# Graph layers on one core: dense tiles of the next layer put into the last slots of a layer, last blocks three slots apart

**Trace summary.** How to read it: one execution, slowest core, us unless ns; L and a number is a source line. 1 busy time by engine, 2 the same in 40 slices (tenths; PEclk the granted TensorE clock), 3 DMA queues, 4 the chain that set the end, 5 groups by cost and what they waited for, 6 DMA issues and landing times.

```text
span 2869.2 us, 41377 instructions
## 1 busy us (share of the span) xinstructions
PE 2335.2 (81%) x12546; PEld 1893.4 (66%) x12546; DVE 1320.3 (46%) x3055; ACT 1200.5 (42%) x2355; POOL 1682.8 (59%) x1631
## 2 busy tenths in 40 slices
PE   1356688879888758999999778999999673699998
PEld 1145566657666647788788556788787572688887
DVE  4657666667666422232323212222223264476676
ACT  2513454546555423444344123344443151364553
POOL 0177766667666747777677437777777305234344
PEclk8578899999999979999999669999999855799999
DMA  4567998998899969999898559889887674333322
GB/s 150 194 192 215 302 309 289 313 315 308 300 310 322 308 215 330 326 327 331 305 343 289 161 207 327 304 303 319 297 306 262 185 240 138 88 110 104 101 93 47
DMA packets 297888, 708.95 MB, mean 247 GB/s; under 512 B 36031, under 2 KB 151816, under 8 KB 290005
## 3 DMA queue, kind: packets, MB, share of 16 engines
q0 software_dynamic: 123056, 394.64, 41.7%
q1 hardware_dynamic: 172454, 310.22, 31.3%
q10 hardware_dynamic: 2176, 1.63, 0.2%
HBM read 608.89 MB, written 95.15 MB: 245 GB/s over the span
## 4 chain that ended last, share of the span: by engine, by line
PE 47%; issue 5%; DVE 5%; POOL 4%; DMA 2%; ACT 1%; DVEq 0%; POOLq 0%; SPq 0%; ACTq 0%
PE bank L1523 20%; PE bank L1683 5%; PE bank L1420 4%; PE bank L1347 4%; PE bank L1422 3%; PE bank L1361 3%; PE bank L1350 2%; POOL rows L925 2%; PE bank L1661 2%; PE bank L1433 2%; POOL dispatch_dram L962 1%; PE bank L1581 1%; PE bank L1600 1%; DMA h_late<-h_dram 1%; DMA out_dram<-region,numbers 1%
## 5 line engine op out<-in xcount | busy, mean ns | idle before, releaser
L925 POOL DMA_INDIRECT rows<-h_dram,idx_cols x1432 | 1473.7, 1029 | 779.4 <-issue 538.1
L1523 PE MATMUL bank<-a_late,h_late 128*128 128x512 f32 x2400 | 608.1, 403 | 36.2 <-DMA h_late<-h_dram 30.9
L1523 PEld LDWEIGHTS bank<-a_late,h_late 128*128 128x128 f32 x2400 | 449.3, 192 | 139.4 <-issue 50.6
L1420 PE MATMUL bank<-rows,onehot 128*128 128x256 f32 (+1 forms) x1432 | 409.2, 316 | 144.4 <-issue 98.0
L1900 DVE TENSOR_TENSOR agg<-agg,bank 128x256 f32 x358 | 148.9, 416 | 720.5 <-PE bank L1433 717.1
L1420 PEld LDWEIGHTS bank<-rows,onehot 128*128 128x128 f32 x1432 | 287.0, 200 | 167.5 <-issue 155.6
L1108 ACT COPY partial<-bank 128x256 f32<-128x256 f32 (+1 forms) x358 | 133.8, 374 | 599.3 <-PE bank L1422 599.2
L1422 PE MATMUL bank<-rows,onehot 128*128 128x256 f32 x1432 | 378.6, 294 | 0.0
L1884 DVE TENSOR_TENSOR onehot<-iota,rel_cols 128x512 fp32r<-128x512 f32 x358 | 246.0, 688 | 199.7 <-PE bank L1422 189.2
L1161 ACT CAST a_late<-a_late 128x1024 fp32r<-128x1024 uint8 x300 | 303.3, 1049 | 14.6 <-issue 10.4
L1422 PEld LDWEIGHTS bank<-rows,onehot 128*128 128x128 f32 x1432 | 289.6, 202 | 0.2
(11 more groups left out here) (249 smaller groups left out, 3054.5 us busy)
## 6 DMA issues: line engine op xcount, KB each, us to landing
h_late<-h_dram SPq DMA_DIRECT2D x60, 1280.0 KB, 8.0
h_first<-h_dram SPq DMA_DIRECT2D x100, 512.0 KB, 8.5
a_late<-a_dram SPq DMA_DIRECT2D x60, 640.0 KB, 7.9
h_dram<-row_out SPq DMA_DIRECT2D x48, 512.0 KB, 4.7
rows<-h_dram,idx_cols POOLq DMA_INDIRECT x1432
a_dram<-stage SPq DMA_DIRECT2D x12, 1600.0 KB, 7.9
agg<-in_L_ffn_w_dram SPq DMA_DIRECT2D x16, 1024.0 KB, 5.0
a_first<-a_dram SPq DMA_DIRECT2D x100, 128.0 KB, 8.4
```

Source lines behind the costliest of these rows:

```text
L925: pool.indirect_dma_start(row_slot(o)[:, c, 0:2 * D].bitcast(F32), None, h_dram[LAYER_OF[run]], bass.IndirectOffsetOnAxis(ap=idx_cols[:, c ...
L1420: pe.matmul(to[:, 0:width], onehot[:, o % 2, c, :], row_slot(o)[:, c, D:D + width], start=(c == 0), stop=False)
L1523: ins = pe.matmul(bank[per_half * m + w][:, :], h_of(run)[:, q, i, part * D + m * P:part * D + (m + 1) * P], a_of(run)[:, t % A_RING[run], ...
```

**Starting point.**

| what | value |
|---|---|
| profiled execution | 2870.96 us, span 2869.2 us |
| granted TensorE clock, mean | 0.895 |
| TensorE (PE) busy | 2335.2 us, 81% |
| GpSimd (POOL) busy | 1682.8 us, 59% |
| VectorE (DVE) busy | 1320.3 us, 46% |
| ScalarE (ACT) busy | 1200.5 us, 42% |
| HBM traffic over the span | 245 GB/s |

**Task.**

```python
x, src, dst      # x: (6250, 256) float32; 106250 edges, sorted by dst

def gin(h, Wa, ba, Wb, bb):
    agg = h + jax.ops.segment_sum(h[src], dst, num_segments=n)
    hid = jax.nn.relu(agg @ Wa + ba)
    return hid @ Wb + bb

def bn(h, g, b):
    mu = h.mean(axis=0)
    var = h.var(axis=0)
    return (h - mu) * jax.lax.rsqrt(var + BN_EPS) * g + b

h = bn(jax.nn.relu(gin(x, W1a, b1a, W1b, b1b)), g1, be1)
h = bn(jax.nn.relu(gin(h, W2a, b2a, W2b, b2b)), g2, be2)
h = bn(jax.nn.relu(gin(h, W3a, b3a, W3b, b3b)), g3, be3)
x = x + h                      # of layernorm(x)
x = x + ffn(layernorm(x))      # 8 experts
```

**Modification.** Dense tiles of run 2 begin in run 0, from slot 139 on, and those of run 3 in run 2, from slot 87 on: one tile in each slot, then 1, 1, 1 and 5 tiles around the three steps of the last two blocks. The dense work that is left in a run is spread over 85 slots rather than 97. The blocks that start late in a run (from slot 128 of run 0, slot 80 of runs 2 and 3) follow each other by three slots rather than four. The source rows are taken in the order `J_ORDER`, so that a tile's rows are stored before it is due; a load waits for just the blocks that it reads. Rows are stored a slot sooner in SyncE's order, the ring of cast tiles has 6 places rather than 10, and some buffers are moved to make room: the last short block uses banks 4 and 5, as banks 0 to 3 now hold a pass.

```diff
-A_RING = (4, 0, 10, 10)
+A_RING = (4, 0, 6, 6)
 PASS_SLOTS = 25
 DENSE_AT = 34
-DENSE_SLOTS = 97
+DENSE_SLOTS = 85
+BLOCK_SLOTS, LATE_BLOCK_SLOTS, LATE_FROM = 4, 3, (128, 0, 80, 80)
+END_TILES = (1, 1, 1, 5)
+J_ORDER = (2, 3, 0, 1, 4)
...
+def early_from(run):
+    return FLAG_AT + 5 if run == 2 else DENSE_SLOTS + 2
+
+def early_slots(run):
+    if run == 0:
+        return []
+    end = SLOTS_END[before(run)]
+    slots = list(range(early_from(run), end))
+    for k, n in enumerate(END_TILES):
+        slots += [end + k] * n
+    return slots
...
 def tile_slot(run, t):
     if run == 0:
         return DENSE_AT + t * PASS_SLOTS // SRC_TILES
-    return t * DENSE_SLOTS // tiles_of(run)
+    early = len(early_slots(run))
+    return (t - early) * DENSE_SLOTS // (tiles_of(run) - early) if t >= early else -1
 
 def tiles_in(run, s):
-    return [t for t in range(tiles_of(run)) if tile_slot(run, t) == s]
+    tiles = [(run, t) for t in range(tiles_of(run)) if tile_slot(run, t) == s]
+    after = {0: 2, 2: 3}.get(run)
+    if after:
+        tiles += [(after, t) for t, at in enumerate(early_slots(after)) if at == s]
+    return tiles
...
-            s += 4
+            s += BLOCK_SLOTS if s < LATE_FROM[run] else LATE_BLOCK_SLOTS
...
-SLOTS_END = [max(max(PLAN[run]) + 4, slots_of(run) + 2) if PLAN[run] else 0 for run in range(RUNS)]
+    SLOTS_END[_run] = max(max(PLAN[_run]) + 3, slots_of(_run) + 2)
...
-            return short[0], short[1], short_row_out, bank[0:3]
+            return short[0], short[1], short_row_out, (bank[4], bank[5], bank[4])
...
+                if here == run and run > 0:
+                    sp.wait_ge(rows_out, 16 * FULL * run)
+                    sp.wait_ge(short_out, 16 * run)
+                elif run > 0:
+                    blocks, with_short = stored_before(here, range(first, min(first + P * DIGITS, NPAD)))
+                    sp.wait_ge(rows_out, 16 * (FULL * here + blocks))
...
                 pe.wait_ge(added, group_no(run, slots_of(run)))
-                pe.wait_ge(evicted, pass_no(run, passes(run)))
-
-            def finish_layer(run):
-                for step in (mlp_first, mlp_second, mlp_turn):
+            def finish_layer(run, fast=True):
+                for k, step in enumerate((mlp_first, mlp_second, mlp_turn)):
                     step(run, FULL - 1)
                     step(run, FULL)
+                    if fast:
+                        for tile in tiles_in(run, SLOTS_END[run] + k):
+                            dense_tile(*tile)
+                if fast:
+                    for tile in tiles_in(run, SLOTS_END[run] + 3):
+                        dense_tile(*tile)
```

More of the change, by code:

```diff
@@ L165, in unit_place, with before @@
     return q, len(range(q, units_of(0), U_RING[0])) + v // U_RING[2] + 1
+def before(run):
+    return 0 if run == 2 else 2
+def early_from(run):
[8 more added lines that the diff above has]
+    return slots
 def tile_slot(run, t):
@@ L170, in tile_slot, with units_in @@
         return DENSE_AT + t * PASS_SLOTS // SRC_TILES
-    return t * DENSE_SLOTS // tiles_of(run)
+    early = len(early_slots(run))
+    assert early < SRC_TILES
+    return (t - early) * DENSE_SLOTS // (tiles_of(run) - early) if t >= early else -1
 def tiles_in(run, s):
-    return [t for t in range(tiles_of(run)) if tile_slot(run, t) == s]
+    tiles = [(run, t) for t in range(tiles_of(run)) if tile_slot(run, t) == s]
[3 more added lines that the diff above has]
+    return tiles
+def units_in(run, s):
+    units = []
+    if run == 0:
+        if s == DENSE_AT - 2:
+            units += [(0, 0), (0, 1)]
+        units += [(0, u) for u in range(2, units_of(0)) if tile_slot(0, (u - 2) * UNIT[0]) == s]
+    after = {0: 2, 2: 3}.get(run)
+    if after and s == early_from(after) - 2:
+        units += [(after, 0), (after, 1)]
+    for r, t in tiles_in(run, s):
+        if r > 0 and t % UNIT[r] == 0 and 1 <= t // UNIT[r] < units_of(r) - 1:
+            units.append((r, t // UNIT[r] + 1))
+    return units
 def pass_end(run, p):
@@ L218, in plan_blocks, with stored_before @@
     return plan
-PLAN = [plan_blocks(0), {}, plan_blocks(2), plan_blocks(3)]
-ORDER = [list(PLAN[run or 0].values()) + [LAST_BLOCK - 1, LAST_BLOCK] for run in (0, 0, 2, 3)]
-SLOTS_END = [max(max(PLAN[run]) + 4, slots_of(run) + 2) if PLAN[run] else 0 for run in range(RUNS)]
+PLAN, SLOTS_END = [None] * RUNS, [0] * RUNS
+for _run in (0, 2, 3):
+    PLAN[_run] = plan_blocks(_run)
+    SLOTS_END[_run] = max(max(PLAN[_run]) + 3, slots_of(_run) + 2)
+ORDER = [list(PLAN[run].values()) + [LAST_BLOCK - 1, LAST_BLOCK] for run in (0, 0, 2, 3)]
+def stored_before(run, nodes):
+    blocks = [LAG + node // NODES_B for node in nodes]
+    return max(ORDER[run].index(idx) + 1 for idx in blocks if idx != LAST_BLOCK), LAST_BLOCK in blocks
 def turns_before(s):
@@ L261, in gnn_moe_program @@
         slow_rows = placed("slow_rows", [P, ROW_W], F32, ROWS0)
-        slow_onehot = placed("slow_onehot", [P, P], F32, ONEHOT0)
+        SLOW_W = -(-ROW_W // 8) * 8
+        slow_onehot = placed("slow_onehot", [P, P], F32, ROWS0 + SLOW_W)
         A8_0, H_0, A_0 = 0, 2560, 7680
@@ L277, in place @@
             at += words
-            assert at <= ROWS0
+            assert at <= ROWS0 - (DEGS - DEG_FROM)
             return placed(name, shape, dt, at - words)
-        deg_row = place("deg_row", [1, DEGS - DEG_FROM], F32, DEGS - DEG_FROM)
-        deg_full = placed("deg_full", [1, DEGS], F32, 0)
+        DEG0 = ROWS0 - (DEGS - DEG_FROM)
+        assert A_0 + A_RING[2] * PASS_COLS[2] <= DEG0
+        deg_row = placed("deg_row", [1, DEGS - DEG_FROM], F32, DEG0)
+        deg_full = placed("deg_full", [1, DEGS], F32, ROWS0 + SLOW_W + P)
+        assert ROWS0 + SLOW_W + P + DEGS <= REGION
         src_hot = place("src_hot", [P, S_RING, HOT_W], BF16, S_RING * HOT_W // 2)
@@ L301, in gnn_moe_program @@
         below = digit_flat.bitcast(F32)[0:WINDOWS, 0:DENSE_CHUNKS]
-        deg_low = digit_flat.bitcast(F32)[0:DEG_FROM // P, 0:P]
         def a8_of(run):
@@ L381, in gnn_moe_program @@
                    for n, at_byte in enumerate((at_nm, at_fm))]
+        deg_low = nc.alloc_sbuf_tensor_at("deg_low", [DEG_FROM // P, P], F32, offset=at_nm + 4 * 6 * D)
         hid = fm[:, 0:2].rearrange("p a m b -> p (a m b)").rearrange("p (m n) -> p m n", m=HALVES)
@@ L700, in next_degs, with load_unit @@
                     load_degs(run + (n + 2) // NBLOCKS, (n + 2) % NBLOCKS)
-            def load_unit(run, u):
+            def load_unit(here, run, u):
                 q, _ = unit_place(run, u)
                 size, per_pass = UNIT[run], SRC_TILES // UNIT[run]
-                p, j, i = u // per_pass, u % per_pass // (DIGITS // size), u % (DIGITS // size) * size
+                p, nth_j, i = u // per_pass, u % per_pass // (DIGITS // size), u % (DIGITS // size) * size
+                j = J_ORDER[nth_j]
                 sub, subs = PASS_BASE[run][p] // NODES_B, PASS_COLS[run] // NODES_B
-                if run == 0:
-                    sp.wait_ge(a8_out, 16 * (sub + subs))
+                sp.wait_ge(a8_out, 16 * (sub + subs if run == 0 else SUBS))
                 old = (u - U_RING[run] + 1) * size
+                if run == 2 and u < U_RING[run]:
+                    sp.wait_ge(dense_done, tile_no(2, 0))
                 if run > 2 or old > 0:
@@ L715, in load_unit @@
                     sp.wait_ge(dense_done, tile_no(run, old))
+                first = j * P * DIGITS
+                if here == run and run > 0:
[4 more added lines that the diff above has]
+                    sp.wait_ge(rows_out, 16 * (FULL * here + blocks))
+                    if with_short:
+                        sp.wait_ge(short_out, 16 * (here + 1))
                 sp.dma_start(h_of(run)[:, q].bitcast(F32),
-                             h_dram[LAYER_OF[run]][j * P * DIGITS:(j + 1) * P * DIGITS, :].rearrange(
+                             h_dram[LAYER_OF[run]][first:first + P * DIGITS, :].rearrange(
                                  "(c i) d -> c i d", c=P)[:, i:i + size, :]).then_inc(h_in[q], 16)
@@ L722, in _, with finish_rows @@
             general = sp.value_load(general_flag[0:1, 0:1], min_val=0, max_val=1)
+            def finish_rows(run):
+                for k in range(2):
+                    for r, u in units_in(run, SLOTS_END[run] + k):
+                        load_unit(run, r, u)
+                for n in (FULL - 1, FULL):
+                    if run < RUNS - 1:
+                        store_rows(run, n)
+                        if run > 1:
+                            next_degs(run, n)
+                for k in range(2, len(END_TILES)):
+                    for r, u in units_in(run, SLOTS_END[run] + k):
+                        load_unit(run, r, u)
             def zero_fill(e):
@@ L735, in _ @@
                 for s in range(SLOTS_END[0]):
-                    if s - 3 in PLAN[0]:
-                        n = ORDER[0].index(PLAN[0][s - 3])
+                    if s - 2 in PLAN[0]:
```

(73 more changed lines are left out.)

**Effect.** The kernel now needs 1.2% more time.

The change made the kernel slower: 2914.32 us (median of 4, 2905.85 to 2924.35) against 2878.41 us (median of 4, 2877.12 to 2886.67), a ratio of 1.012 with a 95% interval of 1.0082 to 1.0158. The forecast was 2790 us.

A forecast was written before the change was run, and what follows sets the result against it. The prediction took TensorE to pace the middle of runs 2 and 3 and GpSimd their ends, with neither working well between. Savings of 35 (gap), 15 (end) and 40 us (run 3) sum to 90 us, giving 2790 us, range 2745 to 2838.

The forecast's parts named there:

- the sum: Whole kernel: 35 us from the gap between runs 2 and 3, 15 at the end, 40 in run 3, together 90 us saved.
- counted nothing for run 0: Run 0 and its end: no term for the 30.5 us gap after run 0, which has two blocks already.
- the sign of the outcome: Whole kernel: faster by over 0.3% at chance 0.92, within 0.3% at 0.03, slower at 0.05.
- run 3's relief: Run 3's gathers: some 31 tiles (63 us of TensorE) leave, three blocks take back perhaps 15 us; 40 us saved.
- the end: End of run 3: three blocks leave the tail, with a higher clock and reloads beside them; 15 us saved.
- The gap between runs 2 and 3: Three of five blocks go under the gathers; of 63.5 us say 28 us stay, saving 35 us.
- The cap: Run 3: GpSimd's pace, 1.25 us a gather against 1.33, limits the saving over 432 gathers to 35 to 43 us.
- Run 2: counted as nothing: Run 2: hands about 13 tiles to run 0, takes 31 (23 beside gathers) and three blocks more; counted 0 us.
- the idle third of TensorE at the end of run 2: End of run 2's gathers: TensorE idles for a third, so added tiles and blocks fit there, with a clock that no longer drops.
- the clock is higher at this end: End of run 3: a higher clock than between runs 2 and 3, so the same three blocks save 15 us there.
- The strongest way to the other side: Transfers pace the gathers; 44 early tiles before the last blocks add 89 us against 50 saved: 2918 us; slower overall 0.05.
- The gap after run 0: Between run 0 and run 2's gathers: 30.5 us, has two blocks already; no change counted.

**Why the prediction was wrong.**

**The main cause: the store moved ahead by one slot in run 0, which the sum had no term for.** The prediction reckoned with the tails of the runs and counted nothing for run 0, although the earlier store stood in its own account of the change. In the profiles run 0 and its end grew by 65.8 us (1044.7 to 1110.5 us up to the first gather of run 2), more than everything else gained. SyncE works through its list in order: in one instance it issued nothing for 16 us until a block's rows were ready, and then the store and the loads behind it in a burst. At a slot it issues the store of the block begun two slots ago (three before the change), and then the dense loads of that slot, which TensorE needs about two slots later. VectorE finishes those rows in the slot in which the store now stands, so SyncE holds still until that slot has been worked, with the loads behind it: its waits for `row_out` in run 0 went from 160.9 to 308.2 us, and TensorE's waits for the loaded rows `h_first` from 53.4 to 113.8 us.

Put back by one slot, the changed kernel took 2857.12 us instead of 2914.32; put into the old kernel alone, the earlier store took it from 2881.38 to 2936.95 us. Both ways it is 56 to 57 us by the medians (53 and 63 us by the ratios), against a net loss of 36 us: without it the change is 0.65% faster (ratio 0.9935, 0.9912 to 0.9959). So the sign of the outcome is the store's. It is not the whole miss: of the 124 us between forecast and median, 57 us go with the store, and the rest lies mainly in three terms, run 3's relief (40 us forecast, 9.7 found), run 2 (nothing forecast, 26.6 us lost) and the end (15 us forecast, 2.5 found). The old place of the store was no slack; it let SyncE run ahead of VectorE. The Trainium skill, page "DMA: Bandwidth & Descriptors", section "Rules for kernel authors", says to issue a DMA early, to compute, and to wait on its semaphore late. The trace agrees from the other side: with the wait for a block's rows ahead of them, the loads were issued late, and TensorE waited 60.4 us longer for their data.

**The gap between runs 2 and 3: the blocks right, the exact size in part luck.** Three of five blocks were to leave the gap and take 35 us with them. It went from 63.5 to 29.2 us, 34.3 us less. But with the blocks moved and the early tiles of run 3 taken out from beside the gathers, the gap was 37.7 us at a mean granted clock of 0.65, where it is 29.2 us at 1.00 with them. So some 26 us came with the rest of the change, the moved blocks above all, and the last 8.5 us with the tiles and the clock, which the sum did not price.

**Run 3's relief: mechanism right, size wrong.** I let 31 tiles leave run 3 and reckoned 40 us, capped by 1.25 us rather than 1.33 us a gather. The gathers got 9.7 us shorter. The cap was read from windows of 20 us, and it should have been read from what GpSimd waited for in that run. Run 3 of before (1686 to 2260 us) and of after (1743 to 2308 us; total us, times, longest):

```profile
POOL rows L925 <- issue: 126.7, 410, 1.8
...
POOL rows L925 <- PE bank L1422: 21.2, 21, 5.4
```

```profile
POOL rows L1000 <- PE bank L1501: 12.4, 11, 4.2
```

Of the 574 us TensorE held GpSimd up for only 21.2 us; 126.7 us are GpSimd's issue time between gathers and 426 us the gathers themselves, together 1.28 us a gather and not 1.25. So no relief of TensorE could bring more than about 21 us, although TensorE showed as busy without a gap in the window that the cap was read from. After the change the wait is 12.4 us, 9 us less, which is most of the gain. That this floor is GpSimd's own is borne out by two runs: with run 3's tiles thinned out over 97 slots its gathers stayed at 564.6 us, and with 23 tiles given back to run 3 they rose to 586.3 us, as TensorE then made GpSimd wait 32.6 us. Transfers can have stretched the gathers by little: the shortest took 942 ns and the median is 947 ns, so what lies above the median is an estimated 17 us (426 less 432 x 0.947).

**Run 2: counted as nothing, and cost 26.6 us.** I held that the 23 early tiles and three more blocks would fit the idle third of TensorE at the end of run 2. GpSimd's waits for TensorE in run 2's gathers, before and after (total us, times, longest):

```profile
POOL rows L925 <- PE bank L1422: 29.0, 20, 5.6
```

```profile
POOL rows L1000 <- PE bank L1501: 60.2, 38, 4.8
```

By slots (four gathers each), 14.9 us of the loss arose in the first 84 slots (451.0 us before, 465.9 after) and 11.7 us in the last 24 (126.3 and 138.0). With the store put back and the 23 early tiles taken out, the first 84 slots still took 465.9 us, and the last 24 took 124.6; with the tiles in place and the store put back, the last 24 took 128.6, 131.6 and 138.0 us in three profiles. So the moved blocks fitted under the last gathers; the tiles did not quite, and cost 4 to 13 us. The other 15 us lie in the denser first part, for which the prediction had no term: 137 own tiles over 85 slots, 1.61 a slot, where 150 over 97 were 1.55, and by the plan 16 blocks before slot 84 where there were 15. Which of these it is, or another part of the change, was not tried. The rows of run 2 are stored a slot sooner as well, in every run of the changed kernel. SyncE's waits for them rose there from 179.4 to 281.7 us, but no wait of TensorE for loaded rows came of it (17.2 us before, none after).

**The end: 15 us forecast, 2.5 us found.** From the last gather to the end of the kernel it took 609.7 us before and 607.2 us after. With the store put back it took 601.9 to 607.2 us in four profiles. The prediction held that the clock is higher at this end. The first 20 us after the last gather, before and then after (busy us of PE, PEld, DVE, ACT and POOL, then the clock, DMA share and GB/s):

```profile
2259.50:2279.50 20.00, 17.32 (x70) 11.64 (x70) 3.33 (x9) 4.95 (x12) 1.27 (x2) 0.93 0.11 34
```

```profile
2307.80:2327.80 20.00, 13.70 (x41) 8.92 (x40) 1.27 (x3) 1.59 (x4) 1.25 (x2) 0.50 0.97 303
```

Before, the clock was 0.93 there, with the blocks that the change moves away; after, the blocks that stay ran at 0.50. From the start of the last gather to the last matmul of the layer's MLP it took 31 us before and 26 us after. The reload of x, which the prediction had named, also starts sooner, 1 us behind the last gather where it was 19 us (DMA share 0.97 against 0.11). What the missing 12 us are due to was not isolated.

**The strongest way to the other side named about the right time, 2918 us, for the wrong reason.** It had the early tiles cost 89 us on TensorE's path. Measured with the store put back, the 23 tiles of run 3 beside gathers gain 20 us (2877.59 us without them there, 2857.12 us with them). The 13 tiles that run 2 handed to run 0 were not taken out by themselves.

Left open: with the store put back, run 0's last dense matmuls still started 12 to 19 us later than in the one profile of before (992.8 to 999.7 against 980.8 us). The old order of source rows did not bring them forward in its one profile (997.9 us), though by the ratios it may be worth up to 11 us of the kernel's time; some 7 us may be the profiled execution of before being a quick one. The gap after run 0 grew from 30.5 to 35.7 us; it stayed at 35.2 us with the store put back and was 30.8 us with the earlier store alone, so it comes from another part of the change, which was not sought.

**What to carry to other kernels.**

On a queue that works in order, the place of a store is a bound on how far the loads behind it may run ahead: before moving a wait earlier, list what stands behind it and when that is due, and check in the profile both what the queue waits for and what the consumer waits for. A stretch where one engine shows as busy nearly all the time is not always paced by it: what another engine can gain by relief is at most the time for which it waited for the busy one. When a change has several parts, price each edit, the small ones in the issue order too.

**What the runs showed of the hardware.**

An engine that is busy nearly all the time and an engine that runs at its own pace can share one stretch. In run 3 of before, TensorE was busy 525 of 574 us at a granted clock of 0.96, and GpSimd's gathers, 947 ns at the median with about 0.30 us between them, took 553 us by themselves. The gather's own time is not the transfer: the Trainium skill, page "Perfetto Trace Analysis", section "DMA Instruction — SWDGE (GPSIMD)", says that such a record ends when the descriptors are written and not when the data have moved. The trace agrees: 947 ns for the record, 4.8 us at the median until the data land (with the store put back).

A dip of work that the early tiles filled also kept the clock up: in the gap between the runs the granted clock was 0.50 of full speed (1.2 of 2.4 GHz) from 1640 to 1660 us before the change, where TensorE waited between the steps of single blocks, and in a 20 us window of the same gap after it (busy us of PE, PEld, DVE, ACT and POOL, then the clock, DMA share and GB/s) it is 1.00 (2.4 GHz), with GpSimd still idle:

```profile
1720.00:1740.00 20.00, 19.27 (x95) 14.78 (x94) 2.52 (x7) 8.43 (x16) 0.00 (x0) 1.00 0.33 117
```

With the store put back and the early tiles taken out from beside the gathers, the same gap had a mean clock of 0.65; with them in place, 1.00.
